# Rounding the second half of W2 during the attention steps and parking it in DRAM as 8-bit values

### What does this kernel compute?

```python
def weight_quant(w):                              # one scale for the whole matrix
    scale = 1.0 / clip(mean(abs(w)), 1e-5)
    return clip(round(w * scale), -1, 1) / scale
def bitlinear(x, norm_w, w):
    x_q = activation_quant(rmsnorm(x, norm_w))    # 8-bit, one scale per row
    return einsum('bsd,hd->bsh', x_q, weight_quant(w))
# attention: proj = layernorm(x) @ W_in + b_in; y = conv(conv(v, k0) * x1, k1) * x2
x = layernorm(x + (x + y @ W_out + b_out))
h = square(relu(bitlinear(x, norm1_w, w1)))       # w1: 4096 x 1024
x = layernorm(x + bitlinear(h, norm2_w, w2))      # w2: 1024 x 4096
```

### Which lines change?

The attention steps now run eight jobs each instead of seven, 112 in all instead of 96. The 16 new jobs ("keep", steps 15 and 16) round W2's pieces 16 to 31, unclamped before a sign as W1's are, in place into 8-bit values (`stg_w` lies on `stg`), and SP stores each to DRAM, 128 KB, and waits for a store before it loads over that buffer. After `x1_mm` 17 SP reads all 16 back into `wq2b` in two DMAs of 1 MB, between the loads of the first half's pieces. The 16 rounds of that half, and the signs and last steps of ACT and DVE, are gone from behind the attention.

```diff
-    NJ = 96
+    NJ = 112
     def job(k):
-        return ("sum", 0, k) if k < 32 else ("sum", 1, k - 32) if k < 64 else ("round", 0, k - 64)
+        return ("sum", 0, k) if k < 32 else ("sum", 1, k - 32) if k < 64 else \
+            ("round", 0, k - 64) if k < 96 else ("keep", 1, k - 80)
     def jobs_of(i):
-        return (0, 0) if i < 3 else (0, 5) if i == 3 else (7 * i - 23, min(NJ, 7 * i - 16))
+        return (8 * (i - 3), 8 * (i - 2)) if i < 17 else (NJ, NJ)
+    def kept(k):
+        return stg_out[k % 5], 16 * len([m for m in range(96, k + 1) if m % 5 == k % 5])
...
-            if t == 0:
+            if t == 0 and c < 2:
                 e.wait_ge(w2a_done, 4 * (c + 1))
                 e.wait_ge(w2v_done, 4 * (c + 1))
+            elif t == 0 and c == 2:
+                e.wait_ge(wq2b_in, 32)
...
+                    dst = w_piece(w, n)[1] if kind == "round" else stg_w[k % 5][:, 0:D]
+                    e.activation(dst, b[:], ACT.Sign, bias=nmagic,
+                                 saturate=False)._wait_ge(rounded, k - 63).then_inc(job_done, 1)
...
-        for c in range(4):
-            if c == 3:
-                normalise2(17)
-            affine(0, c)
-            for n in range(12 + 3 * c, 15 + 3 * c):
-                w2_round(n)
-        for c in range(4):
-            affine(1, c)
-            for n in range(24 + 3 * c, min(32, 27 + 3 * c)):
-                w2_round(n)
-        for t in range(2, NT):
+        affine(0, 0)
+        w2_round(12)
+        w2_round(13)
+        affine(0, 1)
+        w2_round(14)
+        w2_round(15)
+        affine(0, 2)
+        normalise2(17)
+        affine(0, 3)
+        for t in range(1, NT):
...
         def work(first, end):
             for k in range(first, end):
                 e.wait_ge(job_done, k + 1)
-                load(k + 5)
+                if k < 96:
+                    load(k + 5)
+                    continue
+                e.dma_start(out=sc_w2[k - 96], in_=stg_w[k % 5][:, 0:D]).then_inc(stg_out[k % 5], 16)
+                if k > 96:
+                    e.wait_ge(*kept(k - 1))
+                    load(k + 4)
+        def wq2b_load(h):
+            if h == 0:
+                e.wait_ge(x1_mm, NALL - 1)
+                for k in range(NJ - 5, NJ):
+                    e.wait_ge(*kept(k))
+            e.dma_start(out=wq2b[:, 8 * h * D:8 * (h + 1) * D].rearrange("p (n d) -> p n d", n=8),
+                        in_=sc_w2[8 * h:8 * (h + 1)].rearrange("n p d -> p n d")).then_inc(
+                wq2b_in, 16)
...
             if i == 16:
+                e.wait_ge(*kept(NJ - 1))
+                load(NJ + 4)
                 xp_load(0)
-        w2_next(0, 6)
+        w2_next(0, 4)
         xp_load(1)
+        wq2b_load(0)
+        wq2b_load(1)
+        w2_next(4, 8)
         xp_store(15)
-        w2_next(6, 10)
+        w2_next(8, 11)
         xp_store(16)
-        w2_next(10, 16)
         xp_store(17)
-        w2_next(16, 20)
```

More of the change, by code:

```diff
@@ L87, in build_nc @@
     out_d = nc.dram_tensor("out", [NT * TILE, D], F32, kind="ExternalOutput").ap()
+    sc_w2 = nc.dram_tensor("sc_w2", [16, 128, D], F8, kind="Internal").ap()
     sc_xp = nc.dram_tensor("sc_xp", [NT * TILE, D], BF16, kind="Internal").ap()
@@ L141, in build_nc @@
     stg = [A(f"stg{i}", [128, 1024], F32) for i in range(5)]
+    ar.cur = o_stg
+    stg_w = [A(f"stgw{i}", [128, 4 * D], F8) for i in range(5)]
     ar.cur = o_wq1
@@ L228, in build_nc @@
     stg_in = sems("stg_in", 5)
+    stg_out = sems("stg_out", 5)
+    wq2b_in = sem("wq2b_in")
     ident_in, xpo_out = sem("ident_in"), sem("xpo_out")
@@ L742, in w2_last @@
                 e.wait_ge(v_mm, NALL)
-            if n == 17:
-                e.wait_ge(x1_mm, NALL - 1)
             e.tensor_scalar(w_piece(1, n)[1], stg[(NJ + n) % 5][:], -MAGIC, None, OP.add,
@@ L896, in vector_program @@
         residual(17)
-        w2_last(17)
         eval_up(0, 2)
-        w2_last(19)
-        w2_last(21)
         eval_up(0, 3)
-        w2_last(23)
         for s in range(1, NT + 2):
@@ L912, in vector_program @@
                 eval_up(t, 0)
-                if s == 1:
-                    w2_last(25)
-                    w2_last(27)
                 eval_up(t, 1)
-                if s == 1:
-                    w2_last(29)
-                    w2_last(31)
             if s < NT:
@@ L988, in work @@
                 else:
-                    if n == 0:
+                    if kind == "round" and n == 0:
                         e.wait_ge(x2_mm, 4)
                         e.wait_ge(xpo_set, 1)
-                    e.activation(w_piece(w, n)[1], b[:], ACT.Sign, bias=nmagic,
-                                 saturate=False)._wait_ge(rounded, n + 1).then_inc(job_done, 1)
+                    dst = w_piece(w, n)[1] if kind == "round" else stg_w[k % 5][:, 0:D]
+                    e.activation(dst, b[:], ACT.Sign, bias=nmagic,
+                                 saturate=False)._wait_ge(rounded, k - 63).then_inc(job_done, 1)
         def w2_sign(n):
@@ L997, in w2_sign @@
                 e.wait_ge(v_mm, NALL)
-            if n == 16:
-                e.wait_ge(x1_mm, NALL - 1)
             e.activation(w_piece(1, n)[1], stg[(NJ + n) % 5][:], ACT.Sign, bias=nmagic,
@@ L1103, in scalar_program @@
         square(0, 2)
-        w2_sign(16)
         power(0, 2)
@@ L1109, in scalar_program @@
         square(0, 3)
-        w2_sign(18)
         power(0, 3)
@@ L1115, in scalar_program @@
             square(t, 0)
-            if t == 1:
-                w2_sign(20)
             relu(t, 1)
@@ L1122, in scalar_program @@
             take_xq2T(t - 1, 1)
-            if t == 1:
-                w2_sign(22)
             power(t, 1)
@@ L1127, in scalar_program @@
             square(t, 2)
-            if t == 1:
-                w2_sign(24)
-                w2_sign(26)
             if t >= 2:
@@ L1136, in scalar_program @@
                 quant1(t + 1)
-            if t == 1:
-                w2_sign(28)
             relu(t, 3)
             square(t, 3)
-            if t == 1:
-                w2_sign(30)
             take_xq2T(t - 1, 3)
@@ L1194, in work @@
                 b = stg[k % 5]
-                if kind == "round":
-                    if n == 0:
-                        e.wait_ge(scale_set, 3)
+                if kind != "sum":
+                    if n in (0, 16):
+                        e.wait_ge(scale_set, 3 * w + 3)
                     e.tensor_scalar(b[:], b[:], wq[w][:, 1:2], MAGIC, OP.mult, OP.add)._wait_ge(
@@ L1349, in sync_program @@
             if i == 16:
+                e.wait_ge(*kept(NJ - 1))
+                load(NJ + 4)
                 xp_load(0)
-        w2_next(0, 6)
+        w2_next(0, 4)
         xp_load(1)
+        wq2b_load(0)
+        wq2b_load(1)
+        w2_next(4, 8)
         xp_store(15)
-        w2_next(6, 10)
+        w2_next(8, 11)
         xp_store(16)
-        w2_next(10, 16)
         xp_store(17)
-        w2_next(16, 20)
         for t in range(1, NT):
-            if t == 1:
-                w2_next(20, 27)
             if t + 1 < NT:
```

### Where does the old version spend its time?

The page is one execution under the profiler, slowest core; times in us unless marked ns, Lnnn a source line. Parts: engine busy times, 40 slices in busy tenths (PEclk is TensorE's granted clock), DMA queues, the critical chain, the costliest instruction groups (busy, mean ns, idle before and its releaser), DMA issues.

```text
span 963.7 us, 13377 instructions; the slowest of 8 cores (951.8 to 963.7 us)
## 1 busy us (share of the span) xinstructions
PE 886.3 (92%) x4596; PEld 422.1 (44%) x4596; DVE 676.5 (70%) x848; ACT 594.0 (62%) x939; POOL 323.3 (34%) x369
## 2 busy tenths in 40 slices
PE   5799999999999999765649999999999999999996
PEld 2344444444444444322224444444444444444453
DVE  1568887776667777937546878778787777877763
ACT  4523368766666665437554677666776667766663
POOL 5693004333356666469561111111112111121110
PEclk9989999999899999978778999999999999999999
DMA  9989467667645657553430000000000000000001
GB/s 167 247 163 252 143 191 213 225 218 233 195 126 183 190 171 239 124 195 121 144 119 12 23 33 34 22 24 23 33 34 17 28 22 34 34 14 32 22 23 44
DMA packets 34197, 105.19 MB, mean 109 GB/s; under 512 B 4562, under 2 KB 4690, under 8 KB 34003
## 3 DMA queue, kind: packets, MB, share of 16 engines
q1 hardware_dynamic: 29236, 94.64, 31.2%
q0 software_dynamic: 4896, 9.70, 6.3%
HBM read 101.44 MB, written 12.58 MB: 118 GB/s over the span
## 4 chain that ended last, share of the span: by engine, by line
PE 52%; ACT 17%; issue 10%; POOL 7%; DMA 6%; DVE 6%; SPq 2%; ACTq 0%; POOLq 0%; DVEq 0%
PE ps L395 13%; PE ps L540 13%; PE ps L519 11%; PE ps L483 4%; PE ps L494 4%; ACT sqj L1037 4%; ACT xq2T L978 3%; DMA xr<-x_own 3%; DMA stg<-w_t 3%; PE ps L402 2%; PE ps L461 2%; PE ps L462 2%; ACT wq L992 2%; POOL stg L1220 2%; ACT r1s L1026 2%
## 5 line engine op out<-in xcount | busy, mean ns | idle before, releaser
L519 PE MATMUL ps<-wq,xq1T 128*128 128x512 fp8e4 x1024 | 232.3, 383 | 6.6 <-ACT xq1T L972 6.6
L1207 POOL TENSOR_SCALAR t2f<-r1s,asab 128x1024 f32<-128x1024 f32 x64 | 79.0, 1234 | 368.2 <-ACT r1s L1032 368.2
L519 PEld LDWEIGHTS ps<-wq,xq1T 128*128 128x128 bf16 x1024 | 100.3, 99 | 125.8 <-issue 11.4
L395 PE MATMUL ps<-Wg,xnT 128*128 128x512 bf16 x624 | 143.7, 385 | 2.4 <-ACT xnT L957 2.4
L789 DVE TENSOR_TENSOR t2f<-t2f,nw2r 128x1024 f32<-128x1024 f32 x64 | 80.9, 1264 | 88.8 <-ACT sqj L1037 88.8
L1026 ACT ACTIVATE r1s<-ps,ch 128x1024 f32<-128x1024 f32 x64 | 71.3, 1113 | 88.4 <-PE ps L519 88.4
L540 PE MATMUL ps<-wq2a,xq2T 128*128 128x512 fp8e4 x512 | 115.7, 379 | 0.6 <-ACT xq2T L978 0.6
L540 PE MATMUL ps<-wq2b,xq2T 128*128 128x512 fp8e4 x512 | 115.4, 384 | 0.0
L395 PEld LDWEIGHTS ps<-Wg,xnT 128*128 128x128 bf16 x624 | 61.2, 99 | 75.9 <-issue 13.2
L986 ACT ACTIVATE stg<-stg 128x1024 f32<-128x1024 f32 x64 | 66.8, 1045 | 29.5 <-DMA stg<-w_t 29.2
L791 DVE TENSOR_REDUCE am<-t2f 128x1 f32<-128x1024 f32 x64 | 78.1, 1220 | 2.2
(11 more groups left out here) (127 smaller groups left out, 1326.1 us busy)
## 6 DMA issues: line engine op xcount, KB each, us to landing
stg<-w_t SPq DMA_DIRECT2D x128, 512.0 KB, 6.4
out<-outb SPq DMA_DIRECT2D x16, 512.0 KB, 2.6
xr<-x_own SPq DMA_DIRECT2D x15, 512.0 KB, 5.3
Wg<-W_in POOLq DMA_DIRECT2D x24, 256.0 KB, 29.5
sc_xp<-xpo SPq DMA_DIRECT2D x16, 256.0 KB, 7.5
xp<-sc_xp SPq DMA_DIRECT2D x16, 256.0 KB, 2.6
Wo<-W_out POOLq DMA_DIRECT2D x8, 256.0 KB, 19.0
xrh<-x_halo SPq DMA_DIRECT2D x2, 512.0 KB, 9.0
```

The costliest lines, as they stand in the source:

```text
L395: mm = e.matmul(half(i, h), xnT_b(j)[:, c * 128:(c + 1) * 128], Wg[g][:, c * D + h * 512:c * D + (h + 1) * 512], start=(c == 0), stop=(c = ...
L519: mm = e.matmul(half(i, h), xq1T[t % 2][:, dc * 128:(dc + 1) * 128], wq1[:, o:o + 512], start=(dc == 0), stop=(dc == 7))
L1207: e.tensor_scalar(t2f[c][:], r1s[c % 2][:], asab[:, 0:1], asab[:, 1:2], OP.mult, OP.add)._wait_ge(relu2_set, u + 1).then_inc(h_set, 1)
```

### What were the times without the change?

| what | before |
|---|---|
| time, median of 3 runs | 962.24 us (961.51 to 962.62) |
| the profiled execution's own time, and its span | 965.28 us, 963.7 us |
| PE / DVE / ACT / POOL busy over the span | 92% / 70% / 62% / 34% |
| PE busy of 20.00 us, granted clock, from 440 us | 12.32 us, 0.78 |
| the same from 460, 480 and 500 us | 11.41, 12.01, 13.67 us; 0.71, 0.89, 0.68 |
| 560 to 600 us (FFN): PE busy of 40.00 us, clock | 39.86 us, 1.00 |
| 140 to 160 us (attention): PE busy, DMA share, GB/s | 20.00 of 20.00 us, 0.73, 224 |
| `stg` load, issue to landing, median | 6.4 us for 512 KB |

### Did it help?

New time over old: 1.0018, so close to no change.

| | before | changed |
|---|---|---|
| time, median of 21 runs each, alternating | 962.24 us | 963.46 us |
| ratio, 95% interval | | 1.0018 (1.0009 to 1.0026) |
| the profiled execution's own time, its span | 965.28, 963.7 us | 962.41, 960.8 us |
| PE / DVE / ACT / POOL busy over the span | 92 / 70 / 62 / 34% | 92 / 69 / 63 / 32% |
| `stg` load, issue to landing, median | 6.4 us | 7.2 us |

The time stayed the same within 0.2%: the changed kernel is slower by 0.18%, with an interval that leaves out 1, where I had forecast 941 us. The span of one profiled core is no measure of so small a difference: the cores of one execution differ by more.

A forecast was written before the change was run, and what follows sets the result against it. Tensor work was taken to bound the attention and FFN, but not about 386 to 517 us between. There 26 us come off and 5 us of costs go on, net 21 us off: 941 us, range 931 to 953.

The forecast's parts named there:

- What bounds the stretch, and the gain: Behind the attention, about 386 to 517 us: tensor work does not bound; shorter PE waits and restored clock take 26 us off.
- About 1.2 us more a step fits under PE: Attention rounding steps: POOL busy 25.55 and ACT 27.50 of 40 us, so one more job a step fits under PE.
- I allow 2 us: Keep steps: 128 KB more DMA a job and a store that the next load waits for, allowed 2 us.
- I expect 3 us to reach the first affine: Read-back of 2 MB ahead of loads of pieces 9 to 12: 9 us of DMA, 3 us reaching the first affine.
- The strongest way to slower: Steps 15 and 16: store waits hold PE 10 us a step; read-back delays tile 0 by 10; 966 us; slower 0.05.

### Why was the prediction wrong?

**The main cause.** Rounding the second half of W2 ahead of time gave back 27 us behind the attention, as forecast, but the extra work in the attention, and getting the result into DRAM and back, cost as much: about 10 us for the 16 extra jobs in the attention steps, about 9 to 11 us for a read-back of 2 MB issued ahead of the weight pieces that POOL was about to need, and the rest for stores of 128 KB that the issuing engine waited for and for a load stuck behind them. I compare median spans of the cores that kept their clock. With the second half of W2 neither read nor rounded that median was 926.5 us, and with the extra jobs but no stores and no read-back 936.8 us. The kernel before had 953.8 us on the same chip. The full change had 957.4 us in its own runs on another chip, and beside the kernel before in later runs 955.6 against 954.4 us; so on the chip of the first three it would be at about 955 us, an estimate.

**What bounds the stretch, and the gain: right.** I said that three waits of PE behind the attention, 21.9 us, would shrink to 3 us, that the clock would come back and that tile 1's input would come sooner, 26 us in all. In the changed kernel the three waits together were 2.6 us, the wait for tile 1's input fell from 6.59 to 3.19 us, and the 32 matmuls of `wq2b` took 7.07 us again. From the last row tile's `y2T` (the operator's result, transposed, as ACT copies it) to the fourth FFN tile's `xq1T`, the time on core 0 fell from 102.36 to 75.52 us, by 26.8 us, and leaving the work out altogether gave 27.3 us.

**"About 1.2 us more a step fits under PE": wrong.** I argued from busy shares: POOL 25.55 and ACT 27.50 of 40 us. But a rounding step took 23.34 us, while the summing steps with the same matmuls took 21.6 us; PE's tempo had been lost already. In a rounding step the chain of waits goes round through POOL and ACT alone, each partly idle because it waits for the other, so another job there costs its 1.1 us in full: the step grew to 24.44 us. I also overlooked that with 112 jobs two more steps round that summed before, and these grew from 21.6 to 24.4 and 24.6 us. On cores at full clock the attention steps grew by 10.0 us (256.28 to 266.33 us): 5.8 us from these two, 3.3 us from the eighth job in three rounding steps, and 0.9 us in a summing step. The whole kernel grew by 10.3 us by the jobs alone (926.5 to 936.8 us). PE's busy 38.52 of 40 us had misled me. The Trainium skill, page "Perfetto Trace Analysis", section "Identifying the Most-Contended Engine", says that matmul busy time is no measure of how close one is to the roofline, and that the busy share of weight loads is better. This trace agrees in part: weight loads were busy 17.73 of 40 us in the rounding steps from 320 to 360 us and 19.29 of 40 us in the summing steps from 160 to 200 us, while PE read 38.52 and 40.00; but from 280 to 320 us, rounding too, they read 19.23 and PE 40.00, so there neither number showed the longer step.

**"I allow 2 us" for the stores: mis-sized.** Each of the 16 new jobs makes the issuing engine wait for a store, which takes about 5 us to land, and in step 16 POOL then waits for pieces that were issued late. What I had not looked for is what stands behind those waits in the same program: the load of the first FFN tile's input went out 18.5 us later on core 0 (392.94 against 374.43 us), 12.4 us of it by these waits, and ACT, in its own order, held the last but two output projection for it. The time from `y2T` 14 to `y2T` 15 grew by 12.0 us on core 0, and by 7.5 us or more on every core. Issuing that one load ahead of the last four jobs took it from 32.48 to 24.05 us; the median span of the cores was then 952.2 us, about 3 us under the estimate of 955 us and 5.2 us under the 957.4 us of the other chip.

**"I expect 3 us to reach the first affine": mis-sized.** I had the order right (the read-back ahead of the loads of pieces 9 to 12) and the 9 us of transfer nearly right; the load of piece 9 took 13.25 us to land. Wrong was the thought that most of it would be hidden. POOL had no other piece and waited 14.26 us, DVE's last step of that piece stands ahead of the gate that makes `y2` 17, and the projection waited with it: the time from `y2T` 16 to `y2T` 17 grew by 10.8 us on core 0, to 31.97 us. With the two DMAs issued behind the last piece it took 22.87 us, and the median span of the cores was 946.4 us, 9 to 11 us less than with the change as it was. The Trainium skill, page "DMA: Bandwidth & Descriptors", section "Queues, rings and completion order", says that each DMA engine takes the descriptors of one issuing engine's ring in order; by that rule piece 9 starts behind the whole read-back, and the two traces agree, with 14.26 us of POOL waiting in the one order and 5.70 us in the other.

**The strongest way to slower**, by my account 10 us a step in steps 15 and 16 for stores that starve the ring and another 10 us for the read-back, had the right places and, at 966 us, was nearer than my forecast. Its sizes were off: the read-back cost about what it said, but step 15 took 24.4 to 25.9 us, little more than the other rounding steps (24.4), and only the end of step 16 grew, by 7.5 to 12.0 us. The extra jobs were not in it, so that it came near is in part luck. A time that stays the same, which is what came, had 3 chances in 100 from me. Both should have had more: of the costs I had priced only the 9 us of transfer from a row, while the gain was priced from several.

**What remains.** With both repairs together, the read-back behind the last piece and the first FFN input's load ahead of the last four jobs, the kernel took 948.49 us against 958.91 us before, ratio 0.9894 (0.9874 to 0.9914), and 961.34 us without them. What that kernel still pays above the one with the work left out, 943.9 against 926.5 us in median core spans on two chips, is mostly the extra jobs (10.3 us). The other 7 us I put to the stores and the loads around them, by the traces; that is not shown, as no run took away the stores alone. Nor was it tried to spread the 112 jobs otherwise over the steps, or to see whether another order of POOL's and ACT's work within a rounding step would hide the eighth job.

### What carries over to other kernels?

A half idle engine has room for more work only if it isn't part of a loop: compare the length of a step with what the bounding engine needs for the same work elsewhere, and follow the chain of waits round one step, before calling a job free. Count also how many of the longer steps the extra work makes, and not only what one more job adds to a step. When work is moved by way of DRAM, the bytes need not be the large part of the price (here the same 2 MB, issued later, cost the leg almost nothing); look at what the issuing engine has queued behind each new wait and each new transfer, and put the large transfer that is needed last behind the small ones that are needed next.

### What did the runs show that I had not expected?

A small store is not a quick one in a busy queue: 128 KB took a median of 4.7 us from issue to landing, beside 7.2 us for loads of 512 KB, and each load over a stored buffer waits for one. At the end of step 16 the stores on the chain of waits went out about 5 us apart (380.12, 385.21, 390.79 us), each as soon as the one ahead had landed and let a load go. The granted clock was lower where PE had waited. On the slowest core of each execution, from 500 to 520 us, where the long waits were gone, the share was 1.00 where it had been 0.68, and 32 matmuls of `wq2b` took 7.07 us instead of 9.34; from 400 to 420 us, behind the new waits, it was 0.69 where it had been 0.84.
